# When VectorE makes its one-hots in the linear layers of a four-layer graph network: by half groups of landed gathers, with four buffers

### What is the reference?

```python
def _L1_gnn_ref(x, edge_index, W, b):
    ...
    xw = x @ W
    msg = xw[src] * norm[:, None]
    out = jax.ops.segment_sum(msg, dst, num_segments=N) + b
    return jax.nn.relu(out)
...
def _L3_gnn_ref(embeddings, src, dst, n_nodes):
    ...
    h = embeddings * (out_deg ** (-0.5))[:, None]
    agg = jax.ops.segment_sum(h[src], dst, num_segments=n_nodes)
    return agg * (in_deg ** (-0.5))[:, None]
```

### What was edited?

In layers 1 and 3 the first two and the last two gathers of a group now raise semaphores of their own (`landed_halves`, shared by both layers, so that layer 3 counts on from layer 1). TensorE and ScalarE wait for both halves. Before VectorE makes the step one-hots of group k it waits for the first half of the gathers of group k - 1, and before the destination one-hot (and the source one-hots in layer 1) for the second half. The step one-hots now come first in a group. They have four buffers in place of two, and `made` starts at eight in place of four.

```diff
--- before.py
+++ after.py
@@ -75,6 +75,7 @@
 SG = 4
+STEP_SLOTS = 4
 spread = lambda n, of: [(j + 1) * n // of > j * n // of for j in range(of)]
@@ -235,7 +236,7 @@
         offs, prow = tables_use([2 * NMORE], I16, 1), tables_use([PSTEPS], I16, 1)
-        oh_ss, oh_sd = tables_use([2, P * SG], BF16), tables_use([2, SUPER * SG], BF16)
+        oh_ss, oh_sd = tables_use([STEP_SLOTS, P * SG], BF16), tables_use([STEP_SLOTS, SUPER * SG], BF16)
         blk, iota8 = tables_use([2, 2 * SUPER], BF16), tables_use([SUPER, SG], BF16)
@@ -344,7 +345,8 @@
         attention = dict(prod="combined", red="reduced")
-        L = [dict({key: sem(f"l{n}_{name}") for key, name in names.items()}, land=[sem(f"l{n}_landed{k}") for k in range(R)])
+        landed_halves = [sem(f"rows_landed{k}{half}") for k in range(R) for half in ("a", "b")]
+        L = [dict({key: sem(f"l{n}_{name}") for key, name in names.items()}, land=[sem(f"l{n}_landed{k}") for k in range(R)] if n in (0, 2) else landed_halves)
              for n, names in enumerate((sums | turned | attention, whole, sums | turned, whole))]
@@ -458,7 +460,20 @@
                             to[:, k, u, 0:width], None, table,
-                            bass.IndirectOffsetOnAxis(ap=idx[:, k, u:u + 1], axis=0)).then_inc(s["land"][k], 16)
+                            bass.IndirectOffsetOnAxis(ap=idx[:, k, u:u + 1], axis=0)).then_inc(
+                                s["land"][k if n in (0, 2) else 2 * k + u // 2], 16)
+
+        def before_rounds(n):
+
+            return PROUNDS if n == 3 else 0
+
+        def wait_landed(eng, n, r, k):
+
+            if n in (0, 2):
+                eng.wait_ge(L[n]["land"][k], (r + 1) * 16 * U)
+            else:
+                for half in range(2):
+                    eng.wait_ge(L[n]["land"][2 * k + half], (r + (1 + before_rounds(n))) * (16 * U // 2))
@@ -467,7 +482,7 @@
-            act.wait_ge(L[n]["land"][k], (i + 1) * 16 * U)
+            wait_landed(act, n, i, k)
             act.wait_ge(s_bcc, NTAB)
@@ -484,7 +499,7 @@
             def take(i, b):
-                act.wait_ge(s["made"], i * BPT + (SG + b + 1))
+                act.wait_ge(s["made"], i * BPT + (STEP_SLOTS * SG // 2 + b + 1))
                 nc.scalar.copy(blk[:, b % 2, :], ps[:, 7, :]).then_inc(s["took"], 1)
@@ -569,7 +584,7 @@
             pe.wait_ge(L[n]["oh"], g + 1)
-            pe.wait_ge(L[n]["land"][k], (r + 1) * 16 * U)
+            wait_landed(pe, n, r, k)
             for u in range(U):
@@ -617,7 +632,7 @@
             s, summing = L[n], before_last
-            ss, sd = oh_ss[:, c % 2, :].rearrange("p (n u) -> p n u", u=SG), oh_sd[:, c % 2, :].rearrange("p (n u) -> p n u", u=SG)
+            ss, sd = oh_ss[:, c % STEP_SLOTS, :].rearrange("p (n u) -> p n u", u=SG), oh_sd[:, c % STEP_SLOTS, :].rearrange("p (n u) -> p n u", u=SG)
             pe.wait_ge(s["steps"], i * QPT + c + 1)
@@ -661,7 +676,7 @@
             v.tensor_scalar(iota8[:, P:SUPER, :], iota_i[:, :].unsqueeze(2).to_broadcast([P, P, SG]), float(P), None, ALU.add)
-            v.memset(fell[:, :], 0.0).then_inc(s["made"], SG)
+            v.memset(fell[:, :], 0.0).then_inc(s["made"], STEP_SLOTS * SG // 2)
             v.memset(tile_rows[:, :, :], 0.0).then_inc(s["used"], 2)
@@ -670,31 +685,38 @@
             dve.wait_ge(s["made"], i * BPT + (c * SG // 2 + 2))
-            v.tensor_tensor(oh_ss[:, c % 2, :].rearrange("p (n u) -> p n u", u=SG), iota8[:, 0:P, :],
+            v.tensor_tensor(oh_ss[:, c % STEP_SLOTS, :].rearrange("p (n u) -> p n u", u=SG), iota8[:, 0:P, :],
                             lo_s[:, bass.ds(at, SG)].unsqueeze(1).to_broadcast([P, P, SG]), ALU.is_equal)
-            v.tensor_tensor(oh_sd[:, c % 2, :].rearrange("p (n u) -> p n u", u=SG), iota8[:, :, :],
+            v.tensor_tensor(oh_sd[:, c % STEP_SLOTS, :].rearrange("p (n u) -> p n u", u=SG), iota8[:, :, :],
                             dl_s[:, bass.ds(at, SG)].unsqueeze(1).to_broadcast([P, SUPER, SG]), ALU.is_equal).then_inc(s["steps"], 1)
 ...
             dve.wait_ge(s_smap, 64 * (n // 2 + 1))
+            def after_gathers(i, k, half):
+                at = k - 1
+                dve.wait_ge(s["land"][2 * (at % R) + half], i * (TURN * 16 * U // 2) + (at // R + 1 + before_rounds(n)) * (16 * U // 2))
+
+            def group(i, k, order, d):
+                g = i * GROUPS + k
+                if k > 0:
+                    after_gathers(i, k, 0)
+                step_one_hots(dve, n, i, Q0[k], i * OWN + k * SG)
+                if MORE_AT[k]:
+                    step_one_hots(dve, n, i, Q0[k] + 1, i * MORE + (NOWN + d * SG))
+                dve.wait_ge(s["agg"], g + 1)
+                if k > 0:
+                    after_gathers(i, k, 1)
+                one_hot(dve, n, i * TURN + k // R, k % R)
+                if n == 1:
+                    source_one_hots(dve, i, g * U, order)
+                if n == 1 and EXTRA_AT[k]:
+                    source_one_hots(dve, i, (i * XGROUPS + sum(EXTRA_AT[:k])) * U + PSTEPS, order + 1)
+
             with dve.Fori(0, TURNS) as i:
-                order, d = 0, 0
                 for k in range(GROUPS):
-                    g = i * GROUPS + k
-                    dve.wait_ge(s["agg"], g + 1)
-                    one_hot(dve, n, i * TURN + k // R, k % R)
-                    step_one_hots(dve, n, i, Q0[k], i * OWN + k * SG)
-                    if MORE_AT[k]:
-                        step_one_hots(dve, n, i, Q0[k] + 1, i * MORE + (NOWN + d * SG))
-                        d += 1
-                    if n == 1:
-                        source_one_hots(dve, i, g * U, order)
-                        order += 1
-                        if EXTRA_AT[k]:
-                            source_one_hots(dve, i, (i * XGROUPS + sum(EXTRA_AT[:k])) * U + PSTEPS, order)
-                            order += 1
+                    group(i, k, k + sum(EXTRA_AT[:k]), sum(MORE_AT[:k]))
 ...
```

More of the change, by code:

```diff
@@ L103 @@
 assert SLOTS == 2 * HALF and KEYS >= TILES and NBLK == 2 * WINDOWS
-assert TURNS * TURN_TILES == TILES and TURNS * TURN == PROUNDS and OWN == GROUPS * SG and SBLK * (NSB - 1) == NOWN and QPT % 2 == 0
+assert TURNS * TURN_TILES == TILES and TURNS * TURN == PROUNDS and OWN == GROUPS * SG and SBLK * (NSB - 1) == NOWN and QPT % STEP_SLOTS == 0
 assert sum(EXTRA_AT) == XGROUPS and NMORE >= (WCOLS - 1) + (WCOLS + TILES - 1) and WINDOWS == 2
```

### What does the profiler show before the change?

How to read it: one execution, slowest core, us unless ns; L and a number is a source line. 1 busy time by engine, 2 the same in 40 slices (tenths; PEclk the granted TensorE clock), 3 DMA queues, 4 the chain that set the end, 5 groups by cost and what they waited for, 6 DMA issues and landing times.

```text
span 7986.7 us, 192389 instructions
## 1 busy us (share of the span) xinstructions
PE 6424.9 (80%) x51960; PEld 5632.7 (71%) x51961; DVE 3701.8 (46%) x10295; ACT 2328.5 (29%) x6289; POOL 5671.1 (71%) x5731
## 2 busy tenths in 40 slices
PE   6777788888866777777779999999999677777776
PEld 4777788888755555555559999999998555555555
DVE  5567666666664444444443333333333333333333
ACT  2111111111223333333332222222222334333333
POOL 3777777777745777777747777777777177777776
PEclk7555555555556777777765555555555566666676
DMA  2222222222211111111112222222222111111112
GB/s 67 64 62 60 62 61 59 59 59 56 64 45 41 39 39 40 39 39 39 40 34 39 39 39 39 39 39 39 39 39 36 25 40 39 40 40 39 39 39 43
DMA packets 459596, 360.06 MB, mean 45 GB/s; under 512 B 356514, under 2 KB 364969, under 8 KB 457417
## 3 DMA queue, kind: packets, MB, share of 16 engines
q0 software_dynamic: 183104, 282.04, 15.9%
q1 hardware_dynamic: 275945, 70.81, 4.3%
HBM read 340.25 MB, written 39.31 MB: 48 GB/s over the span
## 4 chain that ended last, share of the span: by engine, by line
PE 26%; DMA 21%; issue 17%; POOL 13%; DVE 11%; ACT 4%; ACTq 3%; DVEq 3%; POOLq 0%; SPq 0%
DMA gat<-rows,idx 16%; POOL gat L459 13%; PE ps L625 5%; PE ps L761 5%; DMA gat<-kv_rows,idx 5%; PE ps L576 5%; PE ps L733 3%; PE ps L1249 3%; ACT acc L488 3%; ACTq L476 2%; PE ps L591 2%; PE ps L407 2%; DVE acc L544 1%; DVE prod L1837 1%; DVEq L544 1%
## 5 line engine op out<-in xcount | busy, mean ns | idle before, releaser
L459 POOL DMA_INDIRECT gat<-rows,idx x4080 | 4020.2, 985 | 1633.1 <-issue 1072.5
L459 POOL DMA_INDIRECT gat<-kv_rows,idx x1616 | 1622.5, 1004 | 570.6 <-issue 474.4
L761 PEld LDWEIGHTS ps<-qy,oht 128*128 128x128 f32 x6464 | 1517.2, 331 | 80.3 <-issue 3.4
L733 PE MATMUL ps<-msg,oh 128*128 128x69 f32 (+1 forms) x6480 | 1501.0, 411 | 4.6 <-DVE msg L1523 2.7
L761 PE MATMUL ps<-qy,oht 128*128 x6464 | 1479.0, 410 | 1.8 <-ACT oht L1093 0.9
L733 PEld LDWEIGHTS ps<-msg,oh 128*128 128x128 f32 x6480 | 1468.0, 331 | 5.9 <-DVE msg L1523 2.9
L625 PE MATMUL ps<-acc 128*128 128x256 bf16 x3360 | 1048.6, 403 | 286.2 <-ACT acc L488 173.7
L488 ACT CAST acc<-ps 128x512 bf16<-128x512 f32 x1680 | 978.6, 582 | 962.9 <-PE ps L625 961.5
L673 DVE TENSOR_TENSOR acc<-acc 128x512 bf16<-128x512 bf16 x840 | 358.4, 427 | 1938.4 <-PE ps L625 1938.4
L576 PE MATMUL ps<-gat,oh 128*128 128x64 bf16 x7392 | 465.8, 224 | 645.6 <-DMA gat<-rows,idx 417.2
L576 PEld LDWEIGHTS ps<-gat,oh 128*128 128x128 bf16 x7392 | 378.6, 125 | 739.5 <-issue 735.2
(11 more groups left out here) (365 smaller groups left out, 5923.9 us busy)
## 6 DMA issues: line engine op xcount, KB each, us to landing
gat<-rows,idx POOLq DMA_INDIRECT x4080
att<-attr_s SPq DMA_DIRECT2D x1620, 16.0 KB
gat<-kv_rows,idx POOLq DMA_INDIRECT x1616, 2.5
attr_s<-in_edge_attr SPq DMA_DIRECT2D x100, 250.0 KB
kv_rows<-stage SPq DMA_DIRECT2D x1, 1792.0 KB, 8.1
kv_rows<-stage SPq DMA_DIRECT2D x1, 1344.0 KB, 6.2
rows<-acc SPq DMA_DIRECT2D x1, 1344.0 KB, 6.3
rows<-qy SPq DMA_DIRECT2D x1, 1344.0 KB, 6.3
```

What stands on the lines that cost most here:

```text
L459: nc.gpsimd.indirect_dma_start(to[:, k, u, 0:width], None, table, bass.IndirectOffsetOnAxis(ap=idx[:, k, u:u + 1], axis=0)).then_inc(s["la ...
L733: mm = nc.tensor.matmul(ps[:, 4 + k % 2, u * width:(u + 1) * width], oh[:, k, u, :], rhs(u), start=True, stop=True)
L761: mm = nc.tensor.matmul(ps[:, 2 + b, u * D:(u + 1) * D], oht[:, b, u, :], qf[:, bass.ds(places[u] * D, D)], start=first is None, stop=True ...
```

### What were the times without the change?

| | |
|---|---|
| median time | 7978.11 us (7973.25 to 7983.24) |
| the profiled execution's own time, its span | 7988.61 us, 7986.7 us |
| PE, PEld busy | 6424.9 us, 5632.7 us |
| DVE busy | 3701.8 us |
| ACT busy | 2328.5 us |
| POOL busy | 5671.1 us |

### What was expected?

GpSimd's gathers were taken to bound both linear layers, with about 170 us of stretch to win. Leaving 0.06, 0.3 or 0.15 us a group, 0.12 to 0.15 goes over 616 groups, 75 to 90 us: 7895 us, 7830 to 7975.

### Faster or slower?

New time over old: 0.9865, so faster.

The kernel takes 7872.38 us in the median (7868.55 to 7890.17), against 7980.67 us for the kernel before in the same rounds: a ratio of 0.9865, 95% interval 0.9842 to 0.9888. The profiled execution spans 7888.4 us, 98.3 us less than before.

What follows compares the result with a forecast made beforehand.

Steps and rivals of the forecast that it cites:

- GpSimd as the bound, and the most that could be won: Both linear layers: GpSimd's gathers set the pace, floor 1.24 us each; about 170 us of stretch is all to win.
- How VectorE delays a gather: Linear layers: an operation running at a gather's start delays it to nearly that operation's end; one begun inside costs nothing.
- Where in a gather a landing falls: Linear layers: a landing comes 0.05 us after a gather began, so VectorE should start just inside a gather.
- the forecast's way to a slower kernel: Landing just before a gather's start: two operations a group hold it, 0.6 us instead of 0.28, about 8170 us; slower 0.12.
- The terms of the sum: Linear layers: stretch left per group by kind, of 0.28 us; averaged, 0.12 to 0.15 us goes over 616 groups.
- ordinary groups: Linear layers: a pair of step one-hots ends before the next gather, leaving 0.06 us of 0.28 us a group.
- layer 1's groups with two source one-hots: Layer 1, where source one-hots follow too: the work outlasts one gather, leaving about 0.15 us a group.
- groups with a second pair: 16 of 44 groups: the work outlasts one gather, leaving about 0.3 us a group.
- The time: Whole kernel: 7895 us, range 7830 to 7975, with 75 to 90 us gained in the linear layers.
- The four buffers: Step one-hots: four buffers keep TensorE from waiting, each landing being a group ahead of the product needing them.

### Why was the prediction right, and where it was off?

The main cause of the gain: in the two linear layers GpSimd issues gathers without a pause, a VectorE one-hot with both inputs in SBUF that is running when a gather starts holds it until 0.122 us before that one-hot's end, and the change makes VectorE start just inside a gather instead of at any time. The gathers' time beyond 0.94 us each fell from 171.8 to 81.7 us, and the layers from 3238.3 to 3148.1 us. With the landing waits taken out and all else of the change kept, that excess was 169.7 us and the kernel as slow as before (1.0003); with only two buffers and the waits kept it was 176.9 us (0.9968).

- GpSimd as the bound, and the most that could be won. The forecast took the linear layers as bounded by GpSimd's issue, with a floor of about 1.24 us a gather and about 170 us of excess above it. Right: in eight traces of differing kernels the two layers took 3066.4 or 3066.5 us and that excess, which was 171.8 us before. Most of the idle time ahead of gathers that was not issue lies in a single wait at each layer's start, of 141.1 and 171.2 us.
- How VectorE delays a gather. The forecast read from two gathers that a running operation holds one to nearly its own end, and that one begun inside a gather costs nothing. The first half holds over 687 gathers of the kernel before, save 18 whose one-hot had begun at most 0.041 us ahead of them: these were not held. The second holds when VectorE was idle before (none of 794 gathers in the changed kernel was held by a one-hot that began less than 0.24 us into it). It fails for a one-hot that stands directly behind a memset: with 1.10 us of memsets ahead of the one-hots, all of 454 gathers that began less than 0.24 us ahead of one were held, and the excess was 277.5 us where 120 to 190 were expected.
- Where in a gather a landing falls. Forecast just inside, from one ScalarE copy 0.05 us behind a gather's start. Right: the pairs that a landing released started 0.13 us (layer 1) and 0.16 us (layer 3) after the nearest gather's start in the median. Only 51 of the 532 came ahead of it, so the forecast's way to a slower kernel, at 8170 us, did not come about. That the place matters, and not the work, a run showed with 0.485 us of memset at the end of a group's one-hots (excess 73.3 us), against the same memset ahead of them (121.7 us) and a longer one of 0.75 us (281.0 us, kernel at 1.0162).
- The terms of the sum. For ordinary groups 0.06 us was left: measured 0.10 us in layer 1, and in layer 3 0.07. For layer 1's groups with two source one-hots 0.15 was left, and 0.15 measured. For groups with a second pair 0.3 was left; this term was too large: 0.17 us in layer 1 and 0.21 in layer 3. The second pair did begin right behind the first in 215 of 224 groups. But in 164 of them the gather met the second pair's short one-hot, was held for 0.10 (layer 1) or 0.15 us (layer 3) in the mean, and the long one then began inside that gather. The sum doesn't follow from its terms either: with 0.06, 0.3 and 0.15 left of 0.28, some 0.10 to 0.12 us a group would go, 64 to 72 us, and not 0.12 to 0.15. What went is 0.146 (90.1 us over 616 groups). That it lies inside the stated span is therefore partly luck: second pairs left less than was allowed for them, ordinary groups somewhat more.
- The time. 7895 us was forecast, 7872.38 measured. The stated 75 to 90 us for the two layers is close to their 90.2; the profiled execution gained another 7.3 us in layer 2, which no step of the forecast had: there the gathers' excess went from 13.2 to 5.9 us. The medians differ by 108 us and the profiled executions by 98; the profiled one after is the longest of its four runs, and what the other 10 us are no trace shows.
- The four buffers. The forecast had them keep TensorE from waiting. That step was wrong: they keep VectorE from waiting for TensorE. With two buffers and the landing waits kept, TensorE ended the wait of the pair's first one-hot 415 times of 420 in layer 3, so that the landing had no say in its start.

### What carries over to other kernels?

Where GpSimd's gathers follow each other without a pause, look at what VectorE runs at each gather's start: here an operation with two SBUF inputs delayed the gather, one with one input in PSUM or a memset didn't. Then the start of VectorE's work can be tied to an event that has a fixed place in GpSimd's rhythm, such as a landing; but it needs enough buffers ahead that this event, and not a free buffer, is the last thing that it waits for: with two buffers in place of four the landing had the last word 4 times in 420. Bring each piece of work to its end before the next gather's start, and check in the trace that the idle time of VectorE ends by that event.

### What did the runs show of the hardware that was not expected?

- A memset of VectorE delays no gather: with 0.485 us of memset at the end of a group's one-hots, the 188 gathers that began during one took 0.944 us in the mean and 0.953 at most. But a two-input operation directly behind a memset holds gathers that start well ahead of that operation's record: up to 0.24 us ahead behind a second memset of 0.28 us (454 of 454 gathers, with 1.10 us of memsets ahead of the pair), up to 0.62 us ahead behind one of 0.75 us (59 of 59). Directly behind another two-input operation that itself ends within 0.12 us of the gather's start, it did not: none of 15 such gathers in the run with 1.10 us, none of 21 in the changed kernel.
- Layer 2, the same code in all eight kernels, took either 6 to 13 us or 34 to 38 us beyond 0.94 us a gather, one execution of each kernel being traced. Together with the same excess of layers 1 and 3 this accounts for the measured ratios to within 14 us: the kernel with two buffers has 95.5 us more of both than the changed one, and its ratio is higher by 0.0103, 82 us of 7980; the one without landing waits has 119.9 us more, and 0.0138, 110 us. For the kernel with two buffers the groups of instructions have its gathers so:

```profile
L461 POOL DMA_INDIRECT gat<-rows,idx x1616 | 1525.3, 944 | 570.4 <-issue 410.8 <-ACT idx L487 81.4 <-DMA rows<-stage 78.2
```

and for the kernel without the landing waits so:

```profile
L461 POOL DMA_INDIRECT gat<-rows,idx x1616 | 1556.9, 963 | 570.7 <-issue 400.2 <-ACT idx L487 92.2 <-DMA rows<-stage 78.3
```

The 19 ns a gather are some 31 us of the program. They are the same delay once more: without the landing waits, 67 gathers of layer 2 were held for 0.48 us in the mean by layer 2's own two-input one-hot, 32.2 us in all, and with two buffers a single one was. The timeline shows one such gather in the first kernel:

```profile
4558.88 0.69 DVE L525 TENSOR_TENSOR oh<-iota,dloc 128x512 f32<-128x512 f32 x1
4558.92 1.47 POOL L461 DMA_INDIRECT gat<-rows,idx  x1 [0.30 <-ACT idx L487]
```

and the like place in the kernel with two buffers:

```profile
4568.24 0.73 DVE L525 TENSOR_TENSOR oh<-iota,dloc 128x512 f32<-128x512 f32 x1
4568.26 0.94 POOL L461 DMA_INDIRECT gat<-rows,idx  x1 [0.30 <-issue]
```

The 67 gathers began 0.045 to 0.157 us after the one-hot that held them; the one in the second timeline began 0.02 us after it, took its 0.94 us, and the one-hot was the longer one. What sets this small lead in one kernel or another is open.
